# The wave-attention stage reordered: gates first, two bank sets, rectifier on ScalarE, output part run one pair apart

## Chip, cores and metric

One NeuronCore of a Trainium2 chip runs the whole program. The metric is device time in microseconds (us), median over runs. Three runs of the kernel before gave 4726.15 us (4723.83 to 4732.79).

## The reference, cut to what matters

The program is a chain of eight blocks on 4096 rows of 128 channels; each block's output is normalised and added to the stream `x`, and the next block reads the normalised stream. The change is in the third block, a wave attention (sequences of 256, 16 heads of 8 channels):

```python
q, k, v, gate_raw = jnp.split(x @ Wqkvg.T + bqkvg, 4, axis=-1)
q_feat, k_feat = jax.nn.elu(q) + 1.0, jax.nn.elu(k) + 1.0
field = scatter(k_feat * v)                       # along the sequence
kernels = exp(-alpha * t) * cos(omega * t + phi)  # normalised, one per head
convolved = causal convolution of field with kernels, head by head
field_c = einsum('ij,bjgd->bigd', softmax(field_coupling), convolved)
output = (q_feat * gather(field_c)) * sigmoid(gate_raw)
return output @ Wout.T + bout
...
x = x + _layernorm(output)                        # then the next block's layernorm of x
```

`elu(z) + 1` is computed as `min(exp(z), 1) + max(z, 0)`.

## The kernel before

The 4096 rows stand as 16 sequences of 256, taken as 8 pairs of 512 rows (`PAIRS = 8`, `PT = 4` tiles of 128 rows, `PN = 512`). Every engine has its own program; semaphores order them, and each engine runs its own instructions strictly in the order written. Eight PSUM banks of 128 x 512 are shared. The block (`wave_block`) has four stages.

The front: SyncE issues nine loads in order (parameters, time, coupling, then the projection weights `w`, `cols` and four others). ScalarE (`act`) and VectorE (`dve`) make the 16 decay kernels in short, dependent steps; they go to DRAM and come back as `toeplitz`, 2 MB.

The projection loop, 8 pairs: TensorE (`pe`) makes four projections into banks 0 to 3 (L2847). ScalarE takes the exponential of two (`ex`, L2800) and, after another table load, the sigmoid of the fourth (`gate`, L2804). VectorE makes the rectified part (`pos`, L2953), joins it with the exponential (L2957), multiplies keys and values (`deposit`, L2964), then query and gate (`query`, L2974). TensorE turns the deposit (L2852), and ScalarE stores it (`field`, L2808). TensorE begins a new pair only after the previous pair's query is made:

```python
pe.wait_ge(taken, i * 4)
pe.wait_ge(bent, i * 2)
for part in range(4):
    pe.matmul(core.bank[part][:], w[:, part, :], ...).then_inc(up, 1)
```

The convolution: 16 heads of three matmuls each (L2864 to L2866), emptied in turn by VectorE and ScalarE (L2760).

The output part, 8 pairs: ScalarE stages a pair (L2819), TensorE turns it (L2872), ScalarE stores it (`wave_t`, L2823), TensorE applies the coupling (L2877), VectorE multiplies by the query (`mixed`, L2985), TensorE projects (`wout` and a one-row bias, L2882 and L2884) into bank 2, VectorE copies the bank to `branch` (L2995). The tail of a pair (`Tail`) takes statistics of the branch (L80, L83), GpSimd raises to the power -1/2 (L90, L92), VectorE applies the norm (L99), adds to `x` (L134), takes statistics of `x`, and after another power writes `fresh` (L99); TensorE turns `fresh` (L171) and ScalarE stores it (`normed_t`, L176). The tail of a pair runs beside the next pair's projection.

Of the kernel before, what the change touches and what calls it, by code (L numbers as in the profile page):

```python
# [20 lines left out]
P = 128  # L21
TILES = SEQS * SEQ // P
PAIRS = SEQS // 2
PT = 4
# [2684 lines left out]
def wave_block(core, tail):  # L2709
# [14 lines left out]
    with ExitStack() as ctx:  # L2724
# [13 lines left out]
        ex, pos = sb("ex", [P, 2, PN]), sb("pos", [P, 2, PN])  # L2738
        gate, deposit = sb("gate", [P, PN]), sb("deposit", [P, PT, P])
        staged, wave_t, mixed = sb("staged", [P, PT, C]), sb("wave_t", [P, PN]), sb("mixed", [P, 2, SEQ])  # L2740
        weights_in, params_in = sem("weights_in"), sem("params_in")
        exp_asked, exp_done = sem("exp_asked"), sem("exp_done")
        kernel_ready, kernel_out, toeplitz_in = sem("kernel_ready"), sem("kernel_out"), sem("toeplitz_in")
        wide_ready, coupler_up, coupler_ready = sem("wide_ready"), sem("coupler_up"), sem("coupler_ready")
        up, bent, taken = sem("up"), sem("bent"), sem("taken")
# [4 lines left out]
        loads = 6  # L2750
# [11 lines left out]

        @block.sync
        def _(sp):
            sp.dma_start(params[:], dram["wave_params"]).then_inc(params_in, 16)
            sp.dma_start(time[:], dram["wave_time"]).then_inc(params_in, 16)
            sp.dma_start(coupling[:], dram["wave_coupling"]).then_inc(params_in, 16)
            for to, what in ((w, "w"), (cols, "cols"), (spread, "spread"), (same, "same"), (wout, "wout"),
                             (bout, "bout")):
                sp.dma_start(to[:], dram[f"wave_{what}"]).then_inc(weights_in, 16)  # L2770
# [9 lines left out]
        def _(act):  # L2780
# [6 lines left out]
            act.activation(stat[:, 0:1], stat[:, 0:1], ACT.Ln, bias=1.0).then_inc(exp_done, 1)  # L2787
            act.wait_ge(exp_asked, 1)
# [5 lines left out]
            act.wait_ge(weights_in, 16 * loads)  # L2794
            with act.Fori(0, PAIRS) as i:
                for part in range(2):
                    act.wait_ge(up, i * 4 + part + 1)

                    act.wait_ge(taken, i * 4)
                    act.activation(ex[:, part, :], core.bank[part][:], ACT.Exp, bias=cols[:, part:part + 1])  # L2800
                act.drain()
                act.sem_inc(bent, 1)
                act.wait_ge(up, i * 4 + 4)
                act.activation(gate[:], core.bank[3][:], ACT.Sigmoid, bias=cols[:, 3:4])  # L2804
                act.drain()
                act.sem_inc(bent, 1)
                act.wait_ge(field_up, i + 1)
                act.activation(field[:, bass.ds(i * PT, PT), :].rearrange("p t c -> p (t c)"), core.bank[4][:],  # L2808
                               ACT.Identity).then_inc(field_down, 1)
# [7 lines left out]
            def stage(i):  # L2817

                act.activation(staged[:], waves[:, bass.ds(i * PT, PT), :], ACT.Identity).then_inc(staged_ready, 1)  # L2819

            def pair(i, has_tail, has_next):
                act.wait_ge(turned, i + 1)
                act.activation(wave_t[:], core.bank[0][:], ACT.Identity).then_inc(wave_t_ready, 1)  # L2823
                if has_next:
                    stage(i + 1)
                if has_tail:
                    tail.act(act, i - 1)

            stage(0)
            pair(0, False, True)  # L2830
            with act.Fori(1, PAIRS - 1) as i:
                pair(i, True, True)
            pair(PAIRS - 1, True, False)
            tail.act(act, PAIRS - 1)

        @block.tensor
        def _(pe):
            pe.wait_ge(weights_in, 16 * loads)
# [3 lines left out]
            with pe.Fori(0, PAIRS) as i:  # L2842
# [3 lines left out]
                for part in range(4):  # L2846
                    pe.matmul(core.bank[part][:], w[:, part, :], core.normed_t[:, bass.ds(i * PN, PN)],  # L2847
                              start=True, stop=True).then_inc(up, 1)
# [1181 lines left out]
```

## Time and profile before

| | |
|---|---|
| median of three runs | 4726.15 us |
| profiled execution, its own time | 4725.69 us |
| its span, first to last instruction | 4723.9 us |
| busy share of the span: TensorE, VectorE, ScalarE, GpSimd | 68%, 53%, 44%, 27% |
| mean granted TensorE clock | 0.81 of full speed |
| the wave block, first load issued to last store | 1351.2 to 1572.2 us |

The profile is one execution of the program, seen by engine: PE is TensorE's matmuls, PEld its weight loads, DVE is VectorE, ACT ScalarE, POOL GpSimd, SP SyncE. L2847 is line 2847 of the kernel. The granted clock is given as a share of 2.4 GHz: 1.00 is 2.4 GHz and 0.50 is 1.2 GHz.

### The profile page before, as it was taken

What the parts mean: (1) busy time and instruction counts of PE and PEld (TensorE: products, weight loads), DVE (VectorE), ACT (ScalarE), POOL (GpSimd) and SP (SyncE); (2) the same over time, 40 slices, a digit from 0 to 9 for tenths busy, and PEclk for the clock granted to TensorE, in tenths of its full rate; (3) what the DMA queues carried; (4) which work ended last, traced back from release to release, by engine and by line L of the source; (5) the groups of instructions that cost most, each with busy time, mean ns of one, the idle gap of its engine ahead of it and who ended that gap; (6) DMA issues with size and microseconds to landing.
All of it is one profiled execution on the core that took longest, in us unless ns stands there. A gap on an engine that the chain in (4) does not pass through costs nothing. (4 is left out here: it accounts for less than half of the span.)

```text
span 4723.9 us, 63204 instructions
## 1 busy us (share of the span) xinstructions
PE 3222.8 (68%) x17578; PEld 2281.3 (48%) x17641; DVE 2489.5 (53%) x6376; ACT 2090.5 (44%) x4706; POOL 1295.1 (27%) x1332
## 2 busy tenths in 40 slices
PE   3649965657637688868885888887277477610498
PEld 1217733447614365636563565555276255510376
DVE  5858845202244676657884444453113455589444
ACT  3446624224432488858884444442154233200132
POOL 1002211232211566536662000000513111165100
PEclk9779978778866799989998898887588566655599
DMA  1430011326410000000000000002365000000000
GB/s 33 74 70 5 9 59 40 109 65 176 134 29 0 19 1 0 1 19 1 1 0 17 1 0 0 0 0 64 111 185 154 14 0 0 2 0 0 19 0 18
DMA packets 156275, 168.96 MB, mean 36 GB/s; under 512 B 24473, under 2 KB 118890, under 8 KB 155722
## 3 DMA queue, kind: packets, MB, share of 16 engines
q1 hardware_dynamic: 141386, 143.92, 11.1%
q0 software_dynamic: 8192, 16.79, 1.2%
q10 hardware_dynamic: 6528, 6.29, 0.9%
q8 instruction: 69, 1.13, 0.1%
q14 instruction: 100, 0.82, 0.1%
HBM read 112.40 MB, written 43.02 MB: 33 GB/s over the span
## 5 line engine op out<-in xcount | busy, mean ns | idle before, releaser
L2523 POOL TENSOR_TENSOR local_size<-local_size,local_half_powers 128x8 f32<-128x8 f32 x128 | 256.5, 2004 | 200.1 <-DVE local_size L2589 196.1
L866 ACT ACTIVATE moe_hid<-bank,moe_record 128x128 f32<-128x128 f32 x736 | 210.5, 371 | 170.7 <-PE bank L774 91.6
L90 POOL TENSOR_TENSOR branch_norm_shifted<-branch_norm_moments,eps 128x4 f32<-128x4 f32 x64 | 12.9, 201 | 982.3 <-DVE branch_norm_moments L83 982.2
L1078 DVE TENSOR_TENSOR moe_outs<-bank,moe_record 128x128 f32<-128x128 f32 x184 | 53.1, 291 | 433.3 <-PE bank L787 300.0
L787 PE MATMUL bank<-moe_seconds,moe_hid 128*128 x1472 | 215.5, 294 | 73.8 <-ACT moe_hid L866 37.4
L2227 PE MATMUL bank<-local_wqkv,local_shifted 128*128 128x512 f32 x384 | 209.6, 639 | 54.2 <-DVEq L2581 23.3
L2032 DVE TENSOR_TENSOR ssm_mixer<-ssm_decay,bank 128x384 f32<-128x384 f32 x256 | 133.1, 552 | 201.7 <-PE bank L1694 177.4
L787 PEld LDWEIGHTS bank<-moe_seconds,moe_hid 128*128 128x128 f32 x1472 | 196.8, 208 | 78.1 <-issue 77.1
L774 PE MATMUL bank<-moe_rows_t,moe_record 128*128 128x128 f32 x1472 | 215.4, 294 | 0.0
L1844 ACT ACTIVATE ssm_decay<-bank 128x384 f32<-128x384 f32 x256 | 120.3, 490 | 191.3 <-PE bank L1667 137.3
L774 PEld LDWEIGHTS bank<-moe_rows_t,moe_record 128*128 128x128 f32 x1472 | 199.6, 210 | 0.2
L903 POOL DMA_INDIRECT moe_found<-moe_sorted_outs,moe_slots x128 | 122.8, 959 | 267.1 <-DMA moe_sorted_outs<-moe_outs 231.6
L2411 ACT ACTIVATE local_probs<-bank,local_peak 128x128 f32<-128x128 f32 x512 | 182.2, 380 | 8.7 <-issue 8.4
L1379 PE MATMUL bank<-ident,attn_scaled 128*128 128x128 f32 x32 | 8.9, 434 | 250.1 <-DVE attn_scaled L1344 250.1
L2515 POOL TENSOR_TENSOR local_turned_part<-local_raw,local_tables 128x512 f32<-128x512 f32 x128 | 165.8, 1295 | 28.1 <-ACT local_raw L2390 26.6
L1694 PE MATMUL bank<-ssm_c_rows,ssm_b_rows 64*128 64x256 f32 (+1 forms) x1024 | 155.4, 389 | 25.5 <-DVE ssm_mixer L2032 24.8
L3547 POOL TENSOR_TENSOR rwkv_added<-rwkv_values_of,rwkv_rows_of 128x256 f32<-128x256 f32 x128 | 80.3, 628 | 286.2 <-PE bank L3522 203.9
L2252 PE MATMUL bank<-local_k_t,local_q_t 128*128 128x128 f32 x1024 | 141.8, 284 | 24.3 <-ACT local_probs L2411 21.5
L2528 POOL TENSOR_TENSOR local_probs<-local_probs,local_total 128x512 f32<-128x512 f32 x128 | 133.3, 1041 | 84.1 <-DVE local_total L2613 84.1
L2252 PEld LDWEIGHTS bank<-local_k_t,local_q_t 128*128 128x128 f32 x1024 | 141.4, 200 | 27.9 <-issue 20.4
L897 POOL DMA_INDIRECT moe_sorted_rows<-normed,moe_slots x128 | 123.4, 964 | 109.1 <-DVEq L1006 70.7
L1603 PE MATMUL bank<-ssm_in_rows,ssm_wbc 128*128 128x512 f32 x256 | 131.5, 658 | 30.3 <-ACT ssm_c_rows L1828 30.3
(592 smaller groups left out, 9424.1 us busy)
## 6 DMA issues: line engine op xcount, KB each, us to landing
moe_record<-in_moe_records_dram SPq DMA_DIRECT2D x184, 322.0 KB
moe_sorted_rows<-moe_found SPq DMA_DIRECT2D x23, 512.0 KB, 6.4
moe_rows_in<-moe_sorted_rows SPq DMA_DIRECT2D x92, 128.0 KB
moe_sorted_outs<-moe_outs SPq DMA_DIRECT2D x92, 128.0 KB
rwkv_kept<-rwkv_keep SPq DMA_DIRECT2D x8, 768.0 KB, 13.5
rwkv_gate<-rwkv_kept SPq DMA_DIRECT2D x8, 512.0 KB, 3.5
moe_seconds<-in_moe_records_dram SPq DMA_DIRECT2D x16, 256.0 KB, 4.6
rwkv_values<-rwkv_sent_v ACTq DMA_DIRECT2D x16, 128.0 KB
```

The source lines that it names most:

```text
L774: last = pe.matmul(hbank[k % 2][:, f * UNIT:(f + 1) * UNIT], record[:, k, f * P:(f + 1) * P], rows_t[:, k % 2, :], start=True, stop=True)
L787: last = pe.matmul(obank[k % 2][:, 0:C], hid[:, k % 2, f, :], second[:, f * C:(f + 1) * C], start=(f == 0), stop=(f == CH - 1))
L866: last = act.activation(hid[:, k % 2, f, :], hbank[k % 2][:, f * UNIT:(f + 1) * UNIT], ACT.Gelu_apprx_tanh, bias=record[:, k, B1 + f:B1 + ...
L1603: last = pe.matmul(bank[0:rows, :], wbc[:, n, :], source, start=True, stop=True)
L1694: last = pe.matmul(gbank[k][:, to:to + width], b_rows[low, h // 2, rows:rows + P], c_rows[low, h // 2, rows:rows + width], start=True, sto ...
L2032: dve.tensor_tensor(mixer[:, slot, :], decay[:, u % 2, :], scored, ALU.mult).then_inc(mixer_done, 1)
L2227: pe.matmul(bank[:], shifted[:, at, t * P:(t + 1) * P], wqkv[:, part * INNER:(part + 1) * INNER], start=True, stop=True).then_inc(a_up, 1)
L2252: last = pe.matmul(bank[:, w * P:(w + 1) * P], q_t[:, j, c, w, :], keys, start=False, stop=(w == WINDOWS - 1))
L2411: last = act.activation(probs[:, u % 2, w, :], sbank[u % 2][:, w * P:(w + 1) * P], ACT.Exp, bias=peak[:, u % 2, w:w + 1], accum_out=total[ ...
L2515: pool.tensor_tensor(turned_part[:, m % 2, :].rearrange("p (h s d) -> p h s d", s=2, d=HD // 2), rows, sines.broadcast_to([P, HEADS, 2, HD ...
L2523: pool.tensor_tensor(part, part, half_powers[:], ALU.pow).then_inc(scaled, 1)
L2528: pool.tensor_tensor(probs[:, u % 2], probs[:, u % 2], total[:, u % 2, :].unsqueeze(2).broadcast_to([P, WINDOWS, P]), ALU.mult).then_inc(p ...
```

## The change

Front: `w` and `cols` are loaded right after the parameters, on a count of their own; the four others are counted as `late_in` and waited for only before the output part. Ahead of the projection loop TensorE makes all eight gate projections through banks 0 to 3, and ScalarE their sigmoids, kept in a buffer of eight pairs. ScalarE's exponentials and the sine of the decay kernels follow behind these.

Projection loop: three projections a pair, even pairs in banks 0 to 2 and odd pairs in 3 to 5; `ex`, `pos` and `deposit` have two buffers. ScalarE computes the rectified part with `Relu` from the bank. TensorE may begin pair i when pair i-2 is done, and turns the deposit of pair i-1 behind the projections of pair i. The coupling matrix is now made between this loop and the convolution. The loops are written out.

Output part: buffers and banks twice. A pair's projection is issued one iteration after its coupling, its tail's turn three iterations after. VectorE no longer copies the bank to `branch`: the statistics and the norm read the bank.

```diff
+            act.wait_ge(weights_in, 32)
+            for i in range(PAIRS):
+                act.wait_ge(gate_up, i + 1)
+                act.activation(gate[:, i, :], core.bank[i % 4][:], ACT.Sigmoid, ...).then_inc(gate_done, 1)
             act.wait_ge(exp_asked, 1)
             act.activation(fade[:], time[:], ACT.Exp, scale=stat[:, 1:2])
...
+            for i in range(PAIRS):
+                wait_from(act, taken, i - 1)
                 for part in range(2):
+                    bank = core.bank[3 * (i % 2) + part]
+                    act.wait_ge(up, i * 3 + part + 1)
+                    act.activation(ex[:, i % 2, part, :], bank[:], ACT.Exp, bias=cols[:, part:part + 1])
+                    last = act.activation(pos[:, i % 2, part, :], bank[:], ACT.Relu, bias=cols[:, part:part + 1])
+                last.then_inc(bent, 1)
+                if i > 0:
+                    take_field(i - 1)
...
+            for i in range(PAIRS):                      # ScalarE, output part
                 act.wait_ge(turned, i + 1)
+                wait_from(act, coupled, i - 1)
+                act.activation(wave_t[:, i % 2, :], core.bank[i % 2][:], ACT.Identity).then_inc(wave_t_ready, 1)
+                if i + 2 < PAIRS:
+                    stage(i + 2)
+                if i >= 3:
+                    tail.act(act, i - 3)
...
+            for i in range(PAIRS):                      # TensorE, projections
+                wait_from(pe, bent, i - 1)
+                wait_from(pe, taken, i - 1)
+                for part in range(3):
+                    pe.matmul(core.bank[3 * (i % 2) + part][:], w[:, part, :], ...).then_inc(up, 1)
+                if i > 0:
+                    turn_field(i - 1)
...
+            for i in range(PAIRS):                      # TensorE, output part
+                couple(i)
+                if i + 2 < PAIRS:
+                    turn(i + 2)
+                if i > 0:
+                    project(i - 1)
+                if i >= 3:
+                    tail.pe(pe, i - 3)
...
-                for part in range(2):                   # VectorE
-                    dve.tensor_scalar(pos[:, part, :], core.bank[part][:], cols[:, part:part + 1], 0.0,
-                                      ALU.add, ALU.max)
...
-                dve.tensor_copy(core.branch[:].rearrange("p t c -> p (t c)"), core.bank[2][:])
...
+            for i in range(PAIRS):                      # VectorE, output part
+                mix(i)
+                if i > 0:
+                    branch_moments(i - 1)
+                if i > 1:
+                    tail.dve_fresh(dve, i - 2)
+                if i > 0:
+                    stream(i - 1)
```

`wait_from(engine, semaphore, n)` waits for the count n and does nothing for n below 1. `branch_moments` takes the statistics of the four rows from the bank; `stream` applies the norm from the bank into `branch`, adds it to `x` and takes the statistics of `x`.

## Rows read from the trace of the kernel before

**Rows 1.** Stretches: length, busy PE, PEld, DVE, ACT, POOL (instructions), granted clock, DMA.

```profile
1366.50:1443.80 77.30, 48.92 (x97) 20.06 (x96) 35.26 (x66) 40.41 (x47) 0.00 (x0) 0.81 0.09 27
1443.80:1457.60 13.80, 13.26 (x96) 12.87 (x96) 3.40 (x8) 3.08 (x8) 0.00 (x0) 0.88 0.01 2
1457.60:1573.00 115.40, 76.05 (x208) 46.27 (x208) 55.03 (x224) 13.81 (x24) 19.34 (x32) 0.53 0.00 0
```

**Rows 2.** Timeline of the projection loop's third pair: start, duration, engine, line, operation.

```profile
1386.50 5.17 PE L2847 MATMUL bank<-normed_t,wave_w 128*128 x8 [0.52 <-DVEq L2976]
...
1388.60 0.69 ACT L2800 ACTIVATE wave_ex<-bank,wave_cols 128x512 f32<-128x512 f32 x1 [0.59 <-PE bank L2847]
...
1390.73 1.41 DVE L2953 TENSOR_SCALAR wave_pos<-bank,wave_cols 128x512 f32<-128x512 f32 x2 [4.50 <-ACTq L2801]
...
1392.22 1.29 DVE L2957 SCALAR_TENSOR_TENSOR wave_pos<-wave_ex,wave_pos 128x512 f32<-128x512 f32 x2
...
1395.22 0.69 DVE L2974 TENSOR_TENSOR wave_query<-wave_pos,wave_gate 128x512 f32 x1 [0.30 <-issue]
...
1396.18 4.10 PE L2847 MATMUL bank<-normed_t,wave_w 128*128 x5 [0.52 <-DVEq L2976]
```

**Rows 3.** Groups by line, projection loop: busy us, mean ns, idle before.

```profile
L2804 ACT ACT_TABLE_LOAD x8 | 10.3, 1283 | 1.2 <-issue 1.2
```

**Rows 4.** The same matmuls at either clock, by stretch.

```profile
1376.50:1382.00 5.50, 5.50 (x7) 2.40 (x8) 0.95 (x2) 3.70 (x5) 0.00 (x0) 0.50 0.00 0
...
1415.60:1419.20 3.60, 3.60 (x8) 1.43 (x8) 0.75 (x2) 3.42 (x5) 0.00 (x0) 1.00 0.00 0
```

**Rows 5.** Timeline of the front (SPq: SyncE's issues).

```profile
1352.67 0.42 SPq L2770 DMA_DIRECT2D wave_w<-in_wave_w_dram  x1
...
1353.76 0.20 ACT L2783 ACTIVATE wave_stat<-wave_params 16x1 f32<-16x1 f32 x1 [4.06 <-DMA wave_coupling<-in_wave_coupling_dram]
...
1362.63 0.42 ACT L2791 ACTIVATE wave_turns<-wave_phase 16x256 f32<-16x256 f32 x1
...
1368.05 0.39 SPq L2777 DMA_DIRECT2D wave_toeplitz<-wave_kernel_rows  x1
```

**Rows 6.** DMA issues by line: KB each, us to landing.

```profile
wave_toeplitz<-wave_kernel_rows SPq DMA_DIRECT2D x1, 2048.0 KB, 8.2
```

**Rows 7.** Timeline of one pair of the output part.

```profile
1492.40 1.11 PE L171 MATMUL bank<-ident,fresh 128*128 128x128 f32 x4 [2.28 <-DVE fresh L99]
...
1495.05 2.07 PE L2877 MATMUL bank<-wave_wave_t,wave_coupler 128*128 128x512 f32 x2 [0.69 <-ACT wave_wave_t L2823]
...
1497.28 0.69 DVE L2985 TENSOR_TENSOR wave_mixed<-bank,wave_query 128x510 f32<-128x510 f32 x1 [3.60 <-PE bank L2877]
...
1498.12 0.80 PE L2882 MATMUL bank<-wave_wout,wave_mixed 128*128 128x128 f32 x2 [1.00 <-DVEq L2990]
...
1504.01 0.69 DVE L2995 COPY branch<-bank 128x512 f32<-128x512 f32 x1 [2.45 <-PE bank L2884]
```

**Rows 8.** Timeline of the last pair's tail.

```profile
1564.43 1.12 DVE L99 TENSOR_SCALAR branch<-branch,branch_norm_moments,branch_norm_rstd 128x128 f32<-128x128 f32 x4 [1.46 <-POOL branch_norm_rstd L92]
...
1566.38 0.88 DVE L80 BATCH_NORM_STATS2 x_norm_parts<-x 128x6 f32<-128x128 f32 x4
...
1567.79 0.20 POOL L90 TENSOR_TENSOR x_norm_shifted<-x_norm_moments,eps 128x4 f32<-128x4 f32 x1 [3.40 <-DVE x_norm_moments L83]
...
1569.25 1.12 DVE L99 TENSOR_SCALAR fresh<-x,x_norm_moments,x_norm_rstd 128x128 f32<-128x128 f32 x4 [1.54 <-POOL x_norm_rstd L92]
...
1571.57 0.60 ACT L176 ACTIVATE normed_t<-bank 128x512 f32<-128x512 f32 x1 [8.15 <-PE bank L171]
```

**Rows 9.** Timeline of another block: the same norm read from a bank.

```profile
1339.28 1.37 DVE L99 TENSOR_SCALAR fresh<-bank,x_norm_moments,x_norm_rstd 128x128 f32<-128x128 f32 x4 [1.90 <-POOL x_norm_rstd L92]
```

**Rows 10.** Timeline of ScalarE in another block: exponential (L3705), then rectifiers (L3720).

```profile
726.72 0.63 ACT L3705 ACTIVATE rwkv_spread<-rwkv_spread 128x512 f32<-128x512 f32 x1
...
731.78 0.60 ACT L3720 ACTIVATE rwkv_relu<-bank 128x512 f32<-128x512 f32 x1 [3.75 <-PE bank L3681]
```

More of the change, by code:

```diff
@@ L2793, in _, with take_field @@
             act.sem_inc(exp_done, 1)
[L2794 to L2809 removed]
+            def take_field(i):
+                act.wait_ge(field_up, i + 1)
+                act.activation(field[:, i * PT:(i + 1) * PT, :].rearrange("p t c -> p (t c)"), core.bank[6 + i % 2][:],
+                               ACT.Identity).then_inc(field_down, 1)
+            for i in range(PAIRS):
+                wait_from(act, taken, i - 1)
+                for part in range(2):
+                    bank = core.bank[3 * (i % 2) + part]
[5 more added lines that the diff above has]
+                    take_field(i - 1)
+            take_field(PAIRS - 1)
             take_waves(act, 1)
@@ L2836, in _ @@
+            for i in range(PAIRS - 3, PAIRS):
+                tail.act(act, i)
         @block.tensor
         def _(pe):
-            pe.wait_ge(weights_in, 16 * loads)
+            pe.wait_ge(weights_in, 32)
+            for i in range(PAIRS):
+                wait_from(pe, gate_done, i - 3)
+                pe.matmul(core.bank[i % 4][:], w[:, 3, :], core.normed_t[:, i * PN:(i + 1) * PN],
+                          start=True, stop=True).then_inc(gate_up, 1)
+            pe.wait_ge(gate_done, PAIRS)
@@ new lines, in turn_field @@
+            def turn_field(i):
+                pe.wait_ge(deposit_ready, i + 1)
+                wait_from(pe, field_down, i - 1)
+                for t in range(PT):
+                    last = pe.transpose(core.bank[6 + i % 2][:, t * P:(t + 1) * P], deposit[:, i % 2, t, :], core.ident[:])
+                last.then_inc(field_up, 1)
+            for i in range(PAIRS):
+                wait_from(pe, bent, i - 1)
+                wait_from(pe, taken, i - 1)
+                for part in range(3):
+                    pe.matmul(core.bank[3 * (i % 2) + part][:], w[:, part, :], core.normed_t[:, i * PN:(i + 1) * PN],
+                              start=True, stop=True).then_inc(up, 1)
+                if i > 0:
+                    turn_field(i - 1)
@@ L2895, in _ @@
+            project(PAIRS - 1)
+            for i in range(PAIRS - 3, PAIRS):
+                tail.pe(pe, i)
         @block.gpsimd
@@ L3006, in _ @@
+            for i in range(PAIRS):
+                mix(i)
[5 more added lines that the diff above has]
+                    stream(i - 1)
+            branch_moments(PAIRS - 1)
+            tail.dve_fresh(dve, PAIRS - 2)
+            stream(PAIRS - 1)
             tail.dve_fresh(dve, PAIRS - 1)
```

165 lines of the change are left out of this document (75 added, 90 removed).

## Prediction

> **What bounds the kernel now.** I read the granted clock and the busy time by stretch first, because the whole change lies in one block of 221 us out of 4724. Of its three long stretches only the convolution keeps TensorE full; in the projections and in the output part TensorE, the fullest engine, is busy for some 65%, in the latter at a mean clock of 0.53 [rows 1]. A stretch in which nobody is full waits on a chain, so I read both loops in order of time.
>
> In the projection loop the chain runs round all engines once a pair. TensorE starts the third pair at 1386.50, ScalarE can take the first exponential 2.1 later, VectorE starts the rectifiers at 1390.73 and ends the query at 1395.91, and only then, at 1396.18, do the next projections start [rows 2]: 9.68 us a pair, and eight fill the 77.3 us [rows 1]. The sixteen-odd table loads of 1.28 us [rows 3] look dear but cost little here: the one for the exponential runs while TensorE makes the first projection, the one for the sigmoid while VectorE rectifies.
>
> In the output part one pair takes 1492.40 to 1506.25 on TensorE, about 13.9 us: 1.95 for eight turns, then a wait for `wave_t`, the coupling, a wait of about 1.0 for `mixed`, 5.9 of projection (1498.12 to 1504.01), and 2.4 until `fresh` allows the next turns [rows 7]. That is some 9.7 of work and 4.2 of waits. After the last projection the tail takes 12.7 more, from 1559.4 to 1572.17 [rows 8].
>
> All sums are made against the profiled execution, 4725.7 us; it lies 0.5 below the median. The three runs lie within 0.2% (9 us), about what a measurement can tell from no change.
>
> **The front.** `w` and `cols` move ahead of time and coupling. Two issues of some 0.45 [rows 5] and 256 KB now lie before the coupling, so ScalarE's first activation goes from 1353.8 to about 1355.0 (bounds 1354.7, the issues alone, and 1356). Its short chain with two loads ends 3.3 later; a load for the sigmoid makes 1359.6. TensorE's gates start when `w` lands; its landing has no row, so I take 1354.8, about 3 after its new issue. One projection of two matmuls costs 0.9 at 2.4 GHz (eight matmuls in 3.6) and 1.6 to 1.8 at 1.2 GHz (six to seven in 5.5) [rows 4]. Four banks hold the first gates until the sigmoids begin, the rest follow at 0.9: the last sigmoid ends about 1365.0 (1369 if all run at 1.2 GHz). Queued behind these sigmoids on ScalarE are the exponentials and sine of the decay kernels: a load, some 2.3, and one more load before the loop's first exponential, which starts near 1370.2. Who waits for the sine: VectorE's last preparations and the Toeplitz transfer. It was issued 5.0 after the sine ended [rows 5] and landed 8.2 later [rows 6]; now the sine ends near 1368.6, so it lands near 1382, over 20 us before the convolution wants it. If that cover were gone, each late microsecond would count in full.
>
> **The projection loop.** Per pair VectorE loses the two rectifiers (1.41) and keeps 1392.22 to 1395.91, 3.7 [rows 2]; two of its drains go, worth 0.1: 3.6. ScalarE gets two rectifiers: in another block the same shape from a bank takes 0.60 and follows an exponential without a new load [rows 10]; with a bias I take the exponential's 0.69, overlapped to about 0.6. Four activations are 2.4, and the field store makes it 3.0 a pair. TensorE has three projections and four turns: 3.2 at 2.4 GHz, 6.0 at 1.2 GHz. With two sets of banks, projections of pair i start when the query of i-2 is made; exponentials and rectifiers of pair i are then ready 3.5 later, just before VectorE ends i-1. So at 2.4 GHz VectorE sets 3.6 a pair, at 1.2 GHz TensorE sets 6.0.
>
> VectorE starts at 1370.2 + 2.4 = 1372.6. Pairs 0 and 1 have their projections ready: 7.2. TensorE stood still for about 5 us before pair 2, so I take its clock as fallen, as in the old loop's second pair, which ran 5.5 us at 0.50, though the sixth ran at 1.00 throughout [rows 4]; pairs 2 and 3 cost 4.9 and 4.7, and behind two dense pairs I take 2.4 GHz for the rest: four times 3.6. That ends 31.2 after the start, at 1403.8; the last turn, field store and the coupling matrix (moved here, 0.4 of matmul) take 1.0 more. The convolution starts at 1404.8 instead of 1443.8: **39.0 gained**. Bounds: all pairs at 6.0 give 14 to 18 less; a clock that never falls gives 2.4 more, and nothing makes VectorE's 3.6 shorter.
>
> The Trainium skill speaks against this edit: "ScalarE: Activation LUTs", section "Rules for kernel authors", wants a rectifier on VectorE and not on ScalarE. Had the rectifier stayed there, VectorE's pair would be 5.1, about 10 us more in all. The rows disagree with the rule for this shape: 0.60 on ScalarE against 1.41 for two on VectorE, and VectorE is the fuller engine [rows 2, 10].
>
> **The convolution.** It began at 1.2 GHz after a wait and averaged 0.88 [rows 1]. Now dense projections precede it; the 12% at half speed go: 13.8 x 0.12 = **1.7 gained**, none if the short gap before it is enough to lower the clock.
>
> **The output part.** VectorE loses the copy of 0.69. The norm read from a bank costs 1.37 for 1.12 [rows 9]; the statistics read from a bank I take at the price from SBUF (above: by that same ratio, 0.2 more). Mix 0.9, statistics 1.4, `fresh` 1.2 within GpSimd's 1.46, then norm, addition and statistics 3.6 (3.36 and 0.25) [rows 8, 9]: 7.4 a pair. TensorE's work is not cut: coupling 1.9, turn 0.9, projection 5.8, tail turn 0.9, or 9.5 at 1.2 GHz. No projection waits any more for the mix just ordered, since that was made an iteration before. But a new wait is written into ScalarE's order: from the fourth iteration on, the store of a tail (which waits for TensorE's last step of the iteration) stands ahead of the next `wave_t`, for which TensorE's next coupling waits. Two activations of 0.60, overlapped, make 1.2: 10.7 a pair.
>
> Which clock? In the old output part it was 0.53 on the mean [rows 1], though single projections there ran 5.9 without a wait [rows 7]. Less waiting may raise it, but nothing in these rows shows this mix of matmuls at 2.4 GHz for long, so I take 1.2 GHz. At 2.4 GHz TensorE would need some 5.2 + 1.2 and VectorE's 7.4 would set the pace.
>
> From the first staging: first projection done after 9.7, two pairs at 8.6, four at 10.7 less two turns of 0.9 that no longer follow, then tail turn and last projection 6.7: 9.7 + 17.2 + 41.0 + 6.7 = 74.6. The last tail: statistics 1.4, power 1.46, 3.6, power 1.46, `fresh` to the end 2.9: 10.8. Together 85.4 instead of 114.6 (1457.6 to 1572.2): **29.2 gained**. At 2.4 GHz: 8.5 + 7 x 7.4 + 10.8 = 71.1, another 14.
>
> Sum: 39.0 + 1.7 + 29.2 = 69.9; 4725.7 - 69.9 = **4656 us**.
>
> The late loads cost nothing: they are waited for some 45 us after their issue. The written-out loops I price at zero too, since the written-out convolution ran 96 matmuls in 13.3 of 13.8 us [rows 1].
>
> **The rivals.**
> *Fast output (chance 0.17).* The clock of the output part rises, VectorE paces it: 4725.7 - 39.0 - 1.7 - 43.5 = 4642. For it: no long waits remain. Against it: the 0.53 of before.
> *Slow projections (0.13).* The clock stays at 1.2 GHz through the loop, TensorE sets 6.0 a pair: 4670 to 4674. For it: the old loop's pair at 0.50 [rows 4]. Against it: TensorE would then be full, and where it was full (the convolution) the clock went up.
> *ScalarE the bound (0.05).* Each change between exponential and rectifier loads a table: four of 1.28 a pair, 8.1 us a pair, convolution from about 1438; the gain is 6 + 1.7 + 29.2, or 4689. Against it: [rows 10].
> *Slower (0.03).* The written-out programs have to be fetched, and each of the 16 pairs stalls. It decides from 69.9 / 16 = 4.4 a pair; at 5 the time is 4736. For it: loops of before reused their instructions. Against it: the convolution.
> *No change (0.02).* The same at about 4.4 a pair, near 4726.
>
> My forecast itself keeps 0.60. The range reaches from the fast output, 4640, to the slow projections with a late front, 4678; what lies outside is 1 to 2 in 10. Faster by over 0.2%: 0.95; within 0.2%: 0.02; slower: 0.03.
>
> **What would show it.** Right: pairs of about 3.6 in the second half of the projection loop, VectorE without waits there, at granted clock 1.00; first exponential near 1370 and eight sigmoids before it; convolution from about 1405; output pairs of 8.6 and then 10.7 at clock 0.50, with TensorE's coupling waiting 1.2 for `wave_t`; six table loads in the block. Wrong: a clock above 0.5 in the output part and VectorE full there; 6 us pairs; a table load between exponential and rectifier; long waits put down to issue.

## The result and the profile after

The changed kernel takes 4656.2 us (median of 8 runs, 4642.0 to 4666.8); the kernel before took 4731.3 (median of the ten runs that it is compared with). The ratio is 0.9845, 95% interval 0.9831 to 0.9859: faster by 1.4 to 1.7%. Its profiled execution took 4654.3 us, with a span of 4652.5, against 4725.7 and 4723.9.

The forecast of 4656 agrees with the median better than its parts deserve. In the profiles the block (first load issued to the next block's first load) went from 221.8 to 145.9 us, 75.9 less, where 69.9 was forecast. The profiled execution that the sum was made against lay 5.6 below the median of the ten runs, and the two differences cancel: that the total is hit so closely is luck. The program outside the block, which nobody touched, scatters: the block begins at 1346.5 to 1360.2 in the fourteen profiles of this study, and what follows it takes 3147.6 to 3155.4. A difference of a few us between totals therefore tells nothing, and small verdicts below are read from the lengths of the stages inside the block:

| us in the profile | first load to convolution | convolution | output part | block |
|---|---|---|---|---|
| before | 92.6 | 13.8 | 115.4 | 221.8 |
| after | 52.5 | 13.8 | 79.5 | 145.9 |

The output part runs from the first staging to the next block's first load. The two profiled executions of the changed kernel give 52.5 and 52.9, 13.8 and 13.9, 79.5 and 79.4. The experiments below scatter more in stages whose code they leave alone: 51.1 to 52.9 for front and loop, 78.1 to 79.6 for the output part. Either of the two has to move by about 2 us before its length alone says something; the convolution repeats to 0.2 where the loop ahead of it is left alone.

The stretches of the changed kernel, with the columns of [rows 1]: front, projection loop, convolution, output part, and the output part cut in two:

```profile
1351.40:1370.10 18.70, 14.50 (x28) 6.07 (x28) 4.05 (x17) 14.33 (x21) 0.00 (x0) 0.78 0.08 23
1370.10:1403.90 33.80, 25.06 (x72) 11.68 (x71) 24.84 (x55) 23.70 (x40) 0.00 (x0) 0.85 0.20 64
1403.90:1417.70 13.80, 13.29 (x97) 12.87 (x96) 3.69 (x9) 3.07 (x9) 0.00 (x0) 0.87 0.00 1
1417.70:1497.20 79.50, 63.91 (x208) 41.78 (x208) 51.86 (x216) 13.25 (x24) 19.28 (x32) 0.61 0.00 0
1417.70:1434.70 17.00, 14.69 (x72) 9.80 (x72) 8.13 (x35) 5.49 (x10) 2.45 (x5) 1.00 0.00 0
1434.70:1497.20 62.50, 49.22 (x138) 31.98 (x137) 43.73 (x181) 7.76 (x14) 16.83 (x28) 0.50 0.00 1
```

The loop of 77.3 us became one of 33.8 with VectorE busy for 24.84 of it. The convolution did not change. The output part has the same 208 matmuls as before, but they take 63.91 us instead of 76.05 [rows 1], because for its first 17 us they run at 2.4 GHz and then, to its end, at 1.2 GHz.

The projection loop in order of time: VectorE's first operation on a pair (L2985), TensorE's projections, ScalarE:

```profile
1370.05 0.69 ACT L2815 ACTIVATE wave_ex<-bank,wave_cols 128x512 f32<-128x512 f32 x1
...
1372.57 1.29 DVE L2985 SCALAR_TENSOR_TENSOR wave_pos<-wave_ex,wave_pos 128x512 f32<-128x512 f32 x2 [0.44 <-ACT wave_pos L2816]
...
1375.17 1.12 PE L2859 MATMUL bank<-ident,wave_deposit 128*128 128x128 f32 x4 [4.67 <-DVE wave_deposit L2998]
...
1376.08 4.73 PE L2866 MATMUL bank<-normed_t,wave_w 128*128 128x512 f32 x6
...
1381.03 1.29 DVE L2985 SCALAR_TENSOR_TENSOR wave_pos<-wave_ex,wave_pos 128x512 f32<-128x512 f32 x2 [2.21 <-ACT wave_pos L2816]
...
1388.03 2.81 PE L2866 MATMUL bank<-normed_t,wave_w 128*128 128x512 f32 x6
1388.06 1.29 DVE L2985 SCALAR_TENSOR_TENSOR wave_pos<-wave_ex,wave_pos 128x512 f32<-128x512 f32 x2 [0.18 <-ACT wave_pos L2816]
...
1390.72 0.66 PE L2859 MATMUL bank<-ident,wave_deposit 128*128 128x128 f32 x4
...
1391.68 1.29 DVE L2985 SCALAR_TENSOR_TENSOR wave_pos<-wave_ex,wave_pos 128x512 f32<-128x512 f32 x2 [0.38 <-ACT wave_pos L2816]
...
1395.09 1.29 DVE L2985 SCALAR_TENSOR_TENSOR wave_pos<-wave_ex,wave_pos 128x512 f32<-128x512 f32 x2 [0.17 <-ACT wave_pos L2816]
...
1401.37 1.12 PE L2859 MATMUL bank<-ident,wave_deposit 128*128 128x128 f32 x4 [2.96 <-DVE wave_deposit L2998]
...
1403.17 0.79 PE L2875 MATMUL bank<-wave_spread,wave_coupling_wide 16*128 16x128 f32 x2 [0.69 <-ACT wave_field L2807]
```

Compare the third pair of before [rows 2], where each engine waited for the next and a pair took 9.7. Here VectorE starts pairs at 1388.06, 1391.68 and 1395.09, 3.5 apart in the mean, and waits 0.2 to 0.4 for the rectifier in each. Its own work on a pair is 3.24 (1388.06 to the end of the query at 1391.30), so it is nearly full, but the pace is not its alone: in the four pairs from 1384.65 to 1398.71 it is busy for 11.61 of 14.06 us and TensorE for 13.39. What sets the pace is still a round through the engines: from VectorE's start at 1388.06 to TensorE's turn of the deposit at 1390.72, by the projections behind it at 1391.44 and ScalarE's four activations from 1392.64 on, to VectorE's start at 1395.09 on the pair after next. That round lasts 7.03, and with two sets of banks it yields two pairs. TensorE makes six projection matmuls in 2.81, at 2.4 GHz. Behind its standstill of 4.67 the same six take 4.73, and VectorE waits 2.21 there, the loop's one long wait.

One pair of the output part in its second half, the counterpart of [rows 7]:

```profile
1459.16 1.11 PE L171 MATMUL bank<-ident,fresh 128*128 128x128 f32 x4
...
1459.27 0.89 DVE L80 BATCH_NORM_STATS2 branch_norm_parts<-bank 128x6 f32<-128x128 f32 x4 [3.05 <-PE bank L2912]
...
1460.31 0.60 ACT L176 ACTIVATE normed_t<-bank 128x512 f32<-128x512 f32 x1 [9.03 <-PE bank L171]
1460.81 0.59 ACT L2838 ACTIVATE wave_wave_t<-bank 128x512 f32<-128x512 f32 x1
1461.45 2.08 PE L2902 MATMUL bank<-wave_wave_t,wave_coupler 128*128 128x512 f32 x2 [1.18 <-ACT wave_wave_t L2838]
```

In this pair TensorE waits neither for `mixed` nor for `fresh`. Over the whole part it waits for `mixed` once, 1.3 us (eight times and 7.9 in all before), and for `fresh` twice, 7.1 us, behind the last projection (eight times and 23.8 before). What is left in a pair is 1.18 before the coupling: ScalarE stores the tail (L176), which comes out of TensorE's last step of the iteration, and only then `wave_t` (L2838). VectorE has become the engine that waits, here 3.05 for TensorE's projection.

### The profile page after: what moved, and what is told of

The parts are those of the page before. It is cut to its first block and busy times, and to the rows that moved or that the text cites. A ratio compares the mean times of both kernels' runs of the same rounds, so it can differ in the third digit from the quotient of the medians.

```text
span 4652.5 us, 62854 instructions
## 1 busy us (share of the span) xinstructions
PE 3208.6 (69%) x17578; PEld 2278.6 (49%) x17641; DVE 2474.1 (53%) x6352; ACT 2075.6 (45%) x4707; POOL 1293.3 (28%) x1332
## 5 line engine op out<-in xcount | busy, mean ns | idle before, releaser
L90 POOL TENSOR_TENSOR branch_norm_shifted<-branch_norm_moments,eps 128x4 f32<-128x4 f32 x64 | 12.7, 199 | 931.8 <-DVE branch_norm_moments L83 931.0
L787 PEld LDWEIGHTS bank<-moe_seconds,moe_hid 128*128 128x128 f32 x1472 | 200.0, 211 | 79.6 <-issue 79.0
## 6 DMA issues: line engine op xcount, KB each, us to landing
rwkv_kept<-rwkv_keep SPq DMA_DIRECT2D x8, 768.0 KB, 13.7
```

The source lines that it names most:

```text
L787: last = pe.matmul(obank[k % 2][:, 0:C], hid[:, k % 2, f, :], second[:, f * C:(f + 1) * C], start=(f == 0), stop=(f == CH - 1))
```

## The experiments

Two theories were set against each other throughout. By the first, which is the prediction's, the loops were bound by a chain through all engines; bank sets and distances in the order of work took the waits out, and the loop's pace is now VectorE's work. By its rivals the gain has another source: the gates' move, the table loads, the shorter VectorE work, or the clock. All lengths are of the stages in the table above and are compared with its row "after".

**The rectifier back on VectorE.**

```diff
-   last = act.activation(pos[:, i % 2, part, :], bank[:], ACT.Relu, bias=cols[:, part:part + 1])
+   for part in range(2):       # VectorE, ahead of its products
+       dve.tensor_scalar(pos[:, half, part, :], core.bank[3 * half + part][:], cols[:, part:part + 1], 0.0, ALU.add, ALU.max)
```

> The changed kernel with the rectifier back on VectorE, two instructions a pair from the bank; all else as changed. Theory (VectorE paces the projection loop): its pair goes from 3.45 to about 4.9 us, so from the first load to the convolution 52.5 becomes about 62, and the whole about 4666. Rival (ScalarE is the worse place for a rectifier): 52.5 or less, and the whole 4656 or less.

The front and loop took 59.4, 6.9 more. Its rectifiers:

```profile
1387.14 1.40 DVE L2984 TENSOR_SCALAR wave_pos<-bank,wave_cols 128x512 f32<-128x512 f32 x2
...
1391.77 1.41 DVE L2984 TENSOR_SCALAR wave_pos<-bank,wave_cols 128x512 f32<-128x512 f32 x2
```

The stage was expected at 62. A pair is now 4.63 instead of 3.5. Here the pace is VectorE's own: 3.24 and the 1.40 of the rectifiers, without a wait for ScalarE, while TensorE waits 1.1 a pair for the deposit. In "after" VectorE had some 0.3 a pair to spare, which is why the move cost less than the rectifiers last. One rectifier costs about the same on either engine (0.70 here, 0.68 to 0.70 on ScalarE in "after"), so what decides is which engine has room. The median of 4654.2 (ratio 0.9859, 0.984 to 0.9879) doesn't show these 7 us: its interval overlaps that of "after", and they are smaller than what the untouched program scatters. The rule that the prediction weighed, in the Trainium skill, "ScalarE: Activation LUTs", "Rules for kernel authors" (a rectifier belongs on VectorE), does not hold for this loop: 7 us lost by following it.

**One set of banks.** The projections of pair i wait until pair i-1 is done, as before the change, though they still alternate between the banks; all else stays.

```diff
-   wait_from(pe, bent, i - 1)
-   wait_from(pe, taken, i - 1)
+   if i == 1:
+       turn_field(0)
+   wait_from(pe, bent, i)
+   wait_from(pe, taken, i)
...
-       turn_field(i - 1)
+       turn_field(i)
```

> The changed kernel, but a pair's projections wait until the pair before is done, as with one set of banks; gates first, rectifier on ScalarE and the output part as changed. Theory (the loop gained by letting ScalarE and VectorE work on neighbouring pairs): 7 to 8.5 us a pair instead of 3.5, front and loop 52.5 become 78 to 88, the whole about 4686. Rival (the loop gained by fewer table loads, no gate and less work on VectorE): pairs below 5 us, front and loop under 62.

The front and loop took 82.3, 29.8 more; the total is 4679.5 (ratio 0.9914, 0.9897 to 0.993). VectorE at two neighbouring pairs:

```profile
1402.41 1.29 DVE L2986 SCALAR_TENSOR_TENSOR wave_pos<-wave_ex,wave_pos 128x512 f32<-128x512 f32 x2 [4.80 <-ACT wave_pos L2816]
...
1409.44 1.29 DVE L2986 SCALAR_TENSOR_TENSOR wave_pos<-wave_ex,wave_pos 128x512 f32<-128x512 f32 x2 [3.79 <-ACT wave_pos L2816]
```

The same 3.2 of work, and here 3.8 to 4.8 of wait for what ScalarE makes of a projection that has not been allowed to start. The two starts are 7.03 apart: it is the very round of "after", which now yields one pair instead of two. (Other pairs are 7.7 to 8.5 apart; the granted clock of front and loop is 0.77 here and was 0.83.) So 29.8 of the 40.1 that this stage gained hang on the two sets of banks. The gates and the rectifier without them leave 92.6 - 82.3 = 10.3.

**The gates back in the loop.** Each pair makes its own gate in banks 6 and 7, behind its exponentials and rectifiers.

```diff
     last.then_inc(bent, 1)
+    act.wait_ge(gate_up, i + 1)
+    act.activation(gate[:, i, :], core.bank[6 + i % 2][:], ACT.Sigmoid, bias=cols[:, 3:4]).then_inc(gate_done, 1)
...
+    wait_from(pe, field_down, i - 1)
+    pe.matmul(core.bank[6 + i % 2][:], w[:, 3, :], core.normed_t[:, i * PN:(i + 1) * PN], ...).then_inc(gate_up, 1)
```

> The changed kernel with the gates back in the projection loop: the fourth projection goes through the field's bank, ScalarE takes its sigmoid behind the rectifiers, with a table load to the sigmoid and one back each pair. Theory (with pairs overlapped, ScalarE's table loads are no longer hidden): ScalarE needs 3.0 + 0.6 + 2 x 1.28 = 6.2 us a pair against VectorE's 3.45; the first exponential starts 1.5 earlier; front and loop go from 52.5 to about 72, the whole to about 4675. Rival (the loads stay hidden behind other work, as in the loop before): front and loop 55 or less.

The front and loop took 66.4, 13.9 more; the median is 4665.2 (ratio 0.9857, 0.9842 to 0.9872). ScalarE, one round of the loop:

```profile
1391.21 0.69 ACT L2816 ACTIVATE wave_gate<-bank,wave_cols 128x512 f32<-128x512 f32 x1
1391.80 0.59 ACT L2804 ACTIVATE wave_field<-bank 128x512 f32<-128x512 f32 x1
1392.40 1.28 ACT L2812 ACT_TABLE_LOAD   x1
1393.70 0.69 ACT L2812 ACTIVATE wave_ex<-bank,wave_cols 128x512 f32<-128x512 f32 x1
...
1396.14 1.28 ACT L2816 ACT_TABLE_LOAD   x1
1397.43 0.69 ACT L2816 ACTIVATE wave_gate<-bank,wave_cols 128x512 f32<-128x512 f32 x1
```

From gate to gate 6.22, without a gap: two loads make 2.56 of it. The very loads that ran beside TensorE's and VectorE's work in the loop of before set the pace once the loop is short enough. The pair came out as expected, the stage some 6 below the 72 expected: the sum took eight pairs of "after" at 3.45, where its seven steps from pair to pair are 26.1 us, 3.7 each, with the slow pair among them; and VectorE's first pair started 3.0 earlier, not 1.5. The convolution behind this loop took 14.8 at a granted clock of 0.81, TensorE having waited 4.81 for the last deposit. The load lasts 1.28 and the activation behind it starts 0.02 later. The Trainium skill, "ScalarE: Activation LUTs", "What ACT_TABLE_LOAD costs", counts 2.66 us for a switch, a drain included. By that figure an estimate of this pair is 9.0, and the rows show 6.22.

**The copy of the bank back.** VectorE copies the bank to `branch` again and takes statistics and norm from there.

```diff
-   tail.of_branch.find_moments(dve, out_row(i))
+   dve.tensor_copy(core.branch[:].rearrange("p t c -> p (t c)"), core.bank[4 + i % 2][:])
+   dve.drain()
+   dve.sem_inc(out_taken, 1)
+   tail.dve_branch(dve, i)
```

> The changed kernel with the bank copied to branch again, and statistics and norm read from branch. Theory: VectorE's pair goes from 7.4 to about 8.0 (0.69 and a drain more, 0.25 less on the norm), which shows only in pairs that VectorE paces and in the last tail: the output part of 79.5 (first staging to the next block's first load) becomes 80 to 82. Rival (norms from the bank are a main part of the gain): 84 or more.

The output part took 81.1, 1.6 more and 1.5 above the longest of the runs that leave this part alone:

```profile
1415.70:1496.80 81.10, 63.87 (x208) 41.73 (x208) 55.01 (x224) 13.27 (x24) 19.33 (x32) 0.61 0.00 1
```

VectorE has 3.2 more to do, and about half of it hides in its waits for TensorE. So reading the norm from the bank is worth little here; what it is worth where VectorE sets the pace, as in three experiments below, was not tried. The median (4649.1) is even lower than that of "after", so the totals do not show it.

**Matmuls in the gap before the convolution.** Three matmuls that nobody reads fill TensorE's wait of 2.96 for the last deposit.

```diff
+   pe.wait_ge(taken, PAIRS - 1)
+   for _ in range(3):
+       pe.matmul(core.bank[0][:], w[:, 0, :], core.normed_t[:, 0:PN], start=True, stop=True)
    turn_field(PAIRS - 1)
```

> The changed kernel with three matmuls of 512 columns, whose result nobody reads, put into TensorE's wait of 3.0 us ahead of the last deposit. Theory (the wait lowers the clock, and the convolution begins at 1.2 GHz): the convolution runs at a granted clock of 1.00 and goes from 13.8 to about 12.1. Rival (the shorter wait behind it, for the last field store, or something else lowers it): 13.8, with a clock below 0.9.

The convolution, in the columns of the stretches:

```profile
1412.40:1424.70 12.30, 11.77 (x97) 11.32 (x96) 3.69 (x9) 3.09 (x9) 0.00 (x0) 1.00 0.00 1
```

It runs at 2.4 GHz throughout and takes 12.3 instead of 13.8: 1.5 of the 1.7 that the prediction had expected, and lost to this wait. The shorter wait behind it, 0.69 for the last field store, is still there. The median of 4652.5 does not show it.

**The order of ScalarE.** The next `wave_t` is stored ahead of the tail instead of behind it.

```diff
+   keep(0)
    for i in range(PAIRS):
-       act.wait_ge(turned, i + 1)
-       wait_from(act, coupled, i - 1)
-       act.activation(wave_t[:, i % 2, :], core.bank[i % 2][:], ACT.Identity).then_inc(wave_t_ready, 1)
        if i + 2 < PAIRS:
            stage(i + 2)
+       if i + 1 < PAIRS:
+           keep(i + 1)     # the three lines above, for i + 1
        if i >= 3:
            tail.act(act, i - 3)
```

> The changed kernel, but ScalarE stores the next pair's wave_t before the tail's store. Theory: TensorE's wait of 1.2 us for wave_t, ahead of five couplings, goes; the output part of 78.7 becomes about 73 at 1.2 GHz, the whole about 4650. Rival A: with no wait left in it the clock stays up longer and VectorE's 7.4 a pair sets the pace: 69 to 71. Rival B: something else is late as well, and nothing changes.

The output part took 71.2, 8.3 less, and the median is 4635.8 (ratio 0.9824, 0.9807 to 0.984). Its two stretches, and two pairs in order of time:

```profile
1411.60:1428.70 17.10, 14.84 (x72) 9.84 (x72) 8.22 (x36) 6.05 (x11) 2.60 (x5) 1.00 0.01 1
1428.70:1482.80 54.10, 43.67 (x137) 28.81 (x136) 43.59 (x181) 7.28 (x13) 16.68 (x28) 0.57 0.00 1
```

```profile
1447.90 1.91 PE L2908 MATMUL bank<-wave_wave_t,wave_coupler 128*128 128x512 f32 x2
...
1448.73 0.69 DVE L3018 TENSOR_TENSOR wave_mixed<-bank,wave_query 128x510 f32<-128x510 f32 x1 [0.16 <-issue]
...
1456.15 0.69 DVE L3018 TENSOR_TENSOR wave_mixed<-bank,wave_query 128x510 f32<-128x510 f32 x1 [0.16 <-issue]
...
1456.27 1.91 PE L2908 MATMUL bank<-wave_wave_t,wave_coupler 128*128 128x512 f32 x2
```

The coupling starts without a wait. VectorE takes its next pair 7.42 us later and waits only for its own issue. The wait for `wave_t` was real, and taking it away gave more than it lasted: in "after" it stood ahead of four couplings (1.17 to 1.18 each, 4.7 in all; the expectation counted five), and the second stretch became 8.4 shorter (62.5 to 54.1). Its clock is 0.57 instead of 0.50: TensorE ran at 2.4 GHz again from about 1436 to 1442.5, which may be the rest. At 1.2 GHz TensorE's pair is not below VectorE's: the couplings at 1447.90 and 1456.27 are 8.4 apart. VectorE could keep its 7.42 because TensorE was ahead of it: a pair's mix came 9.7, 8.3 and 7.3 us after its coupling in the last three pairs, a lead that was being used up.

**One matmul for the bias.** Instead of four matmuls with one row, one that spreads the bias over all 512 columns.

```diff
+   pe.matmul(core.bank[4 + i % 2][:].rearrange("p (t c) -> p t c", c=C), core.ones_row[:],
+             bout[:].unsqueeze(1).broadcast_to([1, PT, C]), start=True, stop=False)
    for t in range(PT):
-       pe.matmul(to, flat[:, t * P:(t + 1) * P], wout[:], start=True, stop=False)
-       last = pe.matmul(to, core.ones_row[:], bout[:], start=False, stop=True)
+       last = pe.matmul(to, flat[:, t * P:(t + 1) * P], wout[:], start=False, stop=t == PT - 1)
```

> The changed kernel, but the four one-row bias matmuls of a pair become one of 512 columns ahead of the four others. Theory (TensorE at 1.2 GHz paces the output part): 0.72 x 4 = 2.9 us become about 1 us a pair, the pair goes from 10.6 to 8.7, the output part from 78.7 to about 68, the whole about 4646. Rival A: the clock is up for most of the part and VectorE's 7.4 paces it: 66 to 71 with a granted clock well above 0.6. Rival B: VectorE already paces it, no change.

The output part took 70.3, 9.2 less; the median is 4634.2 (ratio 0.9823, 0.9807 to 0.984). The stretch, and then TensorE on one pair at 1.2 GHz with VectorE's norm:

```profile
1412.00:1482.30 70.30, 46.09 (x160) 26.58 (x160) 51.83 (x216) 13.24 (x24) 19.28 (x32) 0.70 0.00 1
```

```profile
1439.31 1.06 PE L171 MATMUL bank<-ident,fresh 128*128 128x128 f32 x4
...
1444.41 2.07 PE L2909 MATMUL bank<-wave_bout,ones_row 1*128 1x512 f32 x2
1444.44 1.37 DVE L99 TENSOR_SCALAR branch<-bank,branch_norm_moments,branch_norm_rstd 128x128 f32<-128x128 f32 x4 [0.18 <-POOL branch_norm_rstd L92]
...
1446.41 2.08 PE L2913 MATMUL bank<-wave_wout,wave_mixed 128*128 128x128 f32 x8
...
1448.27 1.06 PE L171 MATMUL bank<-ident,fresh 128*128 128x128 f32 x4
...
1450.51 1.12 PE L2902 MATMUL bank<-wave_wave_t,wave_coupler 128*128 128x512 f32 x2 [1.18 <-ACT wave_wave_t L2838]
...
1451.85 1.36 DVE L99 TENSOR_SCALAR branch<-bank,branch_norm_moments,branch_norm_rstd 128x128 f32<-128x128 f32 x4 [0.18 <-POOL branch_norm_rstd L92]
```

A projection takes 3.86 (1444.41 to 1448.27) for 5.63 in "after". The wait for `wave_t` is still there and no longer shows in the time: VectorE's norms are 7.41 apart, and over the eight pairs VectorE is the bound. That is rival A of the expectation, with a clock of 0.70. At 1.2 GHz TensorE's pair is longer than that, 8.96 between its turns at 1439.31 and 1448.27; it has the lead of its start at 2.4 GHz, and from 1450.51 to about 1463 it runs at 2.4 GHz again (the coupling takes 1.12 there).

**These three edits at once.** The edits are those shown above (order of ScalarE, one bias matmul, filled gap).

> The changed kernel with next wave_t ahead of the tail's store, one bias matmul of 512 columns a pair, and the three filling matmuls. Theory (VectorE's 7.4 a pair is the floor of the output part, which either of the first two reaches alone): the output part stays at 70 to 71, the convolution goes to 12.1, the whole to about 4632. Rival (the first two add up, as TensorE still paced part of it): output part 66 or less, the whole below 4628.

```profile
1419.00:1489.30 70.30, 45.58 (x160) 26.81 (x160) 51.86 (x216) 13.33 (x24) 19.33 (x32) 0.68 0.00 0
```

Two ways to relieve TensorE, 71.2 and 70.3 alone, give 70.3 together. They do not add, because over eight pairs either is enough to make VectorE's 7.41 the pace. With both, TensorE's pair is short enough at 1.2 GHz too: at 1456.02, at a granted clock of 0.50, it waits 2.08 for VectorE's mix. The block is 133.7 us, 12.2 less than in "after", and the median 4643.8 (ratio 0.9808, 0.9794 to 0.9821), where about 4632 was expected. By the length of the block it is the best version measured but for the one that follows. Its total isn't told apart from those of either edit alone, whose kernel before was lower in those runs too (4721.4 against 4732.7).

**The first gap filled too.** To these three, five matmuls that nobody reads come into TensorE's first long wait in the projection loop (4.67 in "after").

```diff
+   if i == 1:
+       for _ in range(5):
+           pe.matmul(core.bank[7][:], w[:, 0, :], core.normed_t[:, 0:PN], start=True, stop=True)
    if i > 0:
        turn_field(i - 1)
```

> As all_three, and five more filling matmuls in TensorE's wait of about 4.7 us ahead of the first deposit. Theory (that wait lowers the clock for pairs 2 and 3): no pair of the projection loop starts more than 3.6 us after the one before it, front and loop go from 51.1 to about 49, the whole to about 2 us below the same with three. Rival (the filling delays the first turn, or the clock falls anyway): 51 or more.

```profile
1370.00:1401.20 31.20, 28.83 (x88) 13.14 (x86) 24.59 (x55) 23.70 (x41) 0.00 (x0) 1.00 0.22 69
```

The loop runs at 2.4 GHz throughout. VectorE starts its pairs 3.08 to 3.88 apart in turns, so the pair that took 5.45 in "after" is gone, though single pairs are over the 3.6 that was expected as their most. Two steps are again 7.03 together (1386.53 to 1393.56): the round of the loop as it stands, in which VectorE waits 0.65 in every second pair. The front and loop took 49.7 instead of 51.1. The median, 4642.1 (ratio 0.981, 0.9796 to 0.9824), does not tell it from the kernel with three edits.

**The tail's turn nearer.** TensorE's tail turn and ScalarE's store of it come two iterations after the coupling instead of three.

```diff
-   if i >= 3:
-       tail.pe(pe, i - 3)
+   if i >= 2:
+       tail.pe(pe, i - 2)
```

> The changed kernel with a tail's turn and store two iterations behind its coupling instead of three. Theory (the distance is what took TensorE's wait for fresh away): TensorE reaches the turn when the projection ends, and VectorE has fresh ready 2.6 later (statistics 1.4, fresh 1.2), so each pair at 1.2 GHz costs about 13 us; the output part (79.5 from first staging to the next block's first load) becomes 92 to 98, the whole about 4671. Rival (the double buffers alone made the gain): 81 or less.

The output part took 100.1, 20.6 more (median 4677.1, ratio 0.9886, 0.987 to 0.9901). The tail's turn, then the waits of TensorE in this stretch (total us, times, longest):

```profile
1475.58 1.12 PE L171 MATMUL bank<-ident,fresh 128*128 128x128 f32 x4 [2.71 <-DVE fresh L99]
```

```profile
PE bank L171 <- DVE fresh L99: 27.4, 8, 5.5
```

Here is the wait for `fresh` of [rows 7] again, once a pair. It cost 2 us more than the most expected: the wait for `wave_t` stayed beside it, and the later pairs were 12.6 to 13.7.

**The projection at once.** Each pair is projected in the iteration of its coupling.

```diff
-   if i > 0:
-       project(i - 1)
+   project(i)
```

> The changed kernel with a pair's projection in the iteration of its own coupling, behind the next turn; the tail stays three iterations behind. Theory (one pair apart matters): fresh, now released later against VectorE's order, holds the next mix back, and TensorE waits some 1.7 more a pair; the output part of 79.5 becomes 86 to 92. Rival (the turn put between covers the wait for the mix): 81 or less, the distance of one pair in the projection is worth nothing.

The output part took 99.6, 20.1 more (median 4670.4, ratio 0.9867, 0.9851 to 0.9883). TensorE waits for the mix, and VectorE for the turn of an earlier tail:

```profile
1465.77 0.80 PE L2911 MATMUL bank<-wave_wout,wave_mixed 128*128 128x128 f32 x2 [1.73 <-DVEq L3015]
...
1472.71 1.12 DVE L99 TENSOR_SCALAR fresh<-x,x_norm_moments,x_norm_rstd 128x128 f32<-128x128 f32 x4 [5.57 <-PE bank L171]
```

A later pair is 12.7. The part is 8 us longer than the most expected (86 to 92): the wait for the mix is only 1.7, but behind it VectorE's `fresh` waits for TensorE in five pairs, 5.2 in the mean, which the expectation did not count. TensorE was busy for 70.0 instead of 63.9 with the same matmuls, so part of it is time at 1.2 GHz. How the rest divides was not separated.

**The changed kernel once more**, unchanged, to see whether the 17 us at 2.4 GHz at the start of the output part were of one profile only.

> The changed kernel once more, nothing altered. Theory (the clock of the output part starts at 2.4 GHz and falls for good once its pairs settle): front and loop 51 to 53, convolution 13.8, output part 78 to 81, with a granted clock of about 0.6. Rival (the clock there changes from run to run): an output part that differs by over 3 us.

```profile
1422.30:1439.20 16.90, 14.60 (x71) 9.71 (x72) 8.13 (x35) 5.49 (x10) 2.41 (x4) 1.00 0.00 1
1439.20:1501.70 62.50, 49.19 (x138) 31.99 (x138) 43.74 (x181) 7.76 (x14) 16.88 (x28) 0.50 0.00 1
```

The same again: 16.9 us at 2.4 GHz, then 62.5 at 1.2 GHz.

## Why the prediction was right, and where it was not

*The bound.* Right for the kernel before. A chain through all engines held both loops; undoing the overlap alone gave back 29.8 in the loop, and either distance alone some 20 in the output part. For the kernel after, the loop's new bound was named wrongly, see below. Nothing shows how the two distances add, as undoing both was not tried.

*The front.* Right to a few tenths. In "after", ScalarE's first activation came at 1355.13 (forecast 1355.0), TensorE's gates at 1354.83 (1354.8), the last sigmoid ended at 1365.03 (1365.0), the first exponential came at 1370.05 (1370.2), and VectorE's first operation on a pair at 1372.57 (1372.6). The Toeplitz transfer was issued at 1373.68 and its lateness was covered, as said. The block has the six table loads forecast.

*The loop.* Right that two sets of banks overlap the pairs, 0.9 too long in sum, and close in the pace partly by luck. The step that failed is "at 2.4 GHz VectorE sets 3.6 a pair", with "VectorE without waits there" as its sign. VectorE's work on a pair measured 3.24 (the drains that go were priced at 0.1), and it waits for ScalarE in each pair. The rectifiers of a pair are ready 3.76 after the query of the pair before last (1391.30 to 1395.06), where 3.5 was taken. One size was too long and the other too short, and their sum, 7.0 for two pairs, came out near the forecast's 7.1; but it is a round through the engines that sets it, and not VectorE's work. TensorE's own share was taken too low as well: six matmuls and four turns are 3.47 (2.81 and 0.66), where 3.2 was said.

In the sum, pairs 0 and 1 took 6.25 (7.2 was taken). The pair behind the standstill took 5.45 (4.9), but the one after it, taken as 4.7, already ran at 3.6, and the later ones at 3.5 where 3.6 was taken. From the last query to the convolution it was 1.95, not 1.0. The convolution began at 1403.9 instead of 1404.8. The stage gained 40.1 for the 39.0 forecast; the rectifier's part of it measured 6.9 where "about 10" was said, since the pair grew by 1.13 (4.63 against 3.5) and not by the 1.5 of the forecast (5.1 against 3.6).

*The convolution.* The 1.7 did not come. The step that failed is "dense projections precede it": TensorE waits 2.96 for the last deposit and 0.69 for the last field store just ahead (the last rows of the loop above), and the granted clock was 0.87 where it had been 0.88. The prediction named this reservation and then chose against it. Filling that wait gave 12.3, 1.5 less, so the size was about right and the condition was not met.

*The output part.* The mechanism was right: no waits for `mixed` or `fresh` at the pace of before, and the new wait of TensorE for `wave_t`, forecast as 1.2, is there four times at 1.17 to 1.18, from the fifth coupling on. The size was wrong, from the step "so I take 1.2 GHz". The forecast had 85.4 from first staging to the last store, and 78.7 was measured. All of the difference lies in the first three pairs:

| us | forecast | after |
|---|---|---|
| to the end of the first projection | 9.7 | 8.1 |
| to the end of the third | 17.2 | 12.2 |
| to the end of the last | 47.7 | 47.4 |
| last tail | 10.8 | 11.0 |

The clock that the convolution left, 2.4 GHz, lasted until the third projection was half done. From there on the forecast's terms hold to 0.3. Neither the forecast nor its rival "fast output" is what happened: the clock is at the one level first and at the other afterwards. What stands ahead of the fall is TensorE's one wait for a mix, as VectorE was still busy with the tail of an earlier pair:

```profile
1433.20 0.49 PE L2911 MATMUL bank<-wave_wout,wave_mixed 128*128 128x128 f32 x2 [1.31 <-DVEq L3017]
```

About 1.2 us later the granted clock is 0.50, and the same matmuls take 0.80. The same wait stands at the fall or just ahead of it with ScalarE's order changed (1.31), with one bias matmul (2.69) and with all three edits (2.69). That it lowers the clock is not shown, but it bears on the rival: once TensorE runs at 2.4 GHz, VectorE's 7.4 is the longer pair, and TensorE has to wait.

The rival's other half, that VectorE would pace at 7.4, was shown by the experiments that shorten TensorE's pair. With one edit alone it rests in part on the clock, as TensorE's pair at 1.2 GHz is 8.4 and 9.0 there; with both edits TensorE waits 2.08 for VectorE's mix at 1.2 GHz too.

*The copy.* Taken together with the dearer norm it was a small term; 1.6 was measured for both, in a part that scatters by 1.5.

*The other rivals.* The loop did not stay at 1.2 GHz. No pair stalled as a fetch of code would make it: the written-out loops show no long waits of VectorE put down to issue; those in the rows above are 0.16. ScalarE became the bound only in the experiment that put the sigmoid back into the loop, and no load stands between exponential and rectifier.

Summed: -1.1 in front and loop, +1.7 in the convolution, -6.7 in the output part (against the forecast's terms) make some 6 more than the 69.9 forecast. The difference of the profiled totals, 71.4, is smaller than the block's 75.9 by what the untouched program took longer in that one profile, 4.5.

## What to carry to other kernels

When no engine of a stage is full, look for the engine that each wait ends on and let the next unit of work start before the last is done. Divide one round through all engines by the number of units in flight and compare it with each engine's own work: the longest of them is the new pace. Then count again which engine is full, because what was hidden until then (a table load, an order of two stores, a one-row matmul) is now on the path. In an order written out by hand, put the store that the next step needs ahead of the store that is only a result.

## What the runs showed of the hardware that was not expected

A matmul with a single row on the contracted side takes as long as one with 128: in "after", at 1.2 GHz, the projection's matmul and the bias matmul of one row alternate and each takes 0.72 to 0.73 from start to start:

```profile
1457.71 0.80 PE L2911 MATMUL bank<-wave_wout,wave_mixed 128*128 128x128 f32 x2
1458.44 0.79 PE L2912 MATMUL bank<-wave_bout,ones_row 1*128 1x128 f32 x2
```

Four in a row without the bias between them take 1.86, or 0.47 each (1446.41 to 1448.27 with the single bias matmul). So both kinds became cheaper once they no longer alternated, the bias from four times 0.72 to 2.0. Why the alternation is dear was not tried.

The granted clock depends on what TensorE did just before, also where the matmuls are the same. In the convolution it was 0.81 behind a wait of 4.81, 0.87 behind one of 2.96 and 1.00 when matmuls filled that one; filling took 1.5 us off it, with results that nobody reads.
